# When the spread inverse denominators are turned in the second attention

**Profile.** The page is one execution under the profiler, slowest core; times in us unless marked ns, Lnnn a source line. Parts: engine busy times, 40 slices in busy tenths (PEclk is TensorE's granted clock), DMA queues, the critical chain, the costliest instruction groups (busy, mean ns, idle before and its releaser), DMA issues. The chain is left out here.

```text
span 682.0 us, 12362 instructions
## 1 busy us (share of the span) xinstructions
PE 656.8 (96%) x4078; PEld 445.1 (65%) x4079; DVE 391.9 (57%) x980; ACT 307.5 (45%) x581; POOL 192.2 (28%) x216
## 2 busy tenths in 40 slices
PE   8999999999999999889999799999999999999994
PEld 7777677777674433477877545656555777777773
DVE  4788877878833633889988549222343444444431
ACT  3454345345345556567777532011343444444530
POOL 3100000000000000696676201663023233333334
PEclk9999999999999999999999799999999999999998
DMA  9771000000016000000084200332563676767653
GB/s 293 207 231 47 0 1 0 0 0 0 1 39 209 0 1 9 1 2 3 2 320 177 91 1 16 118 118 85 164 170 51 168 180 178 177 177 177 154 117 38
DMA packets 54109, 63.50 MB, mean 93 GB/s; under 512 B 11394, under 2 KB 38100, under 8 KB 54066
## 3 DMA queue, kind: packets, MB, share of 16 engines
q1 hardware_dynamic: 46146, 52.68, 23.8%
q0 software_dynamic: 7920, 10.27, 8.9%
HBM read 46.12 MB, written 16.65 MB: 92 GB/s over the span
## 5 line engine op out<-in xcount | busy, mean ns | idle before, releaser
L623 PE MATMUL ps<-middle,work 128*128 128x256 f32 (+5 forms) x856 | 173.4, 411 | 1.2 <-ACT work L1398 0.8
L623 PEld LDWEIGHTS ps<-middle,work 128*128 128x128 f32 (+1 forms) x856 | 113.0, 163 | 49.2 <-issue 30.2
L1398 ACT ACTIVATE work<-ps 128x512 f32<-128x512 f32 (+3 forms) x189 | 79.8, 461 | 141.7 <-PE ps L626 130.9
L581 POOL DMA_INDIRECT out_rows<-masks x43 | 67.4, 1568 | 141.9 <-DMA out_rows<-masks 56.7
L623 PE MATMUL ps<-work,late 128*32 128x128 f32 (+2 forms) x928 | 101.2, 315 | 0.0
L623 PEld LDWEIGHTS ps<-work,late 128*32 128x32 f32 (+1 forms) x928 | 82.9, 148 | 20.8 <-issue 12.5
L626 PE MATMUL ps<-consts_sb,work 128*128 128x128 f32 (+1 forms) x520 | 75.6, 275 | 2.9 <-DVE work L1890 2.5
L623 PE MATMUL ps<-early,late 128*128 128x512 f32 (+2 forms) x192 | 77.8, 608 | 0.3 <-ACT early L1548 0.3
L623 PE MATMUL ps<-late,work 32*128 32x154 f32 (+2 forms) x528 | 75.8, 396 | 1.1 <-DVE work L2206 1.0
L626 PEld LDWEIGHTS ps<-consts_sb,work 128*128 128x128 f32 (+1 forms) x520 | 60.7, 140 | 19.1 <-issue 12.5
L520 POOL TENSOR_TENSOR rstd<-var_eps,minus_half 128x4 f32<-128x4 f32 (+1 forms) x11 | 14.3, 1304 | 200.5 <-DVE var_eps L1902 200.4
(11 more groups left out here) (256 smaller groups left out, 904.1 us busy)
## 6 DMA issues: line engine op xcount, KB each, us to landing
late<-in_w SPq DMA_DIRECT2D x36, 512.0 KB, 4.4
early<-in_w SPq DMA_DIRECT2D x16, 512.0 KB, 10.8
expert_rows<-work SPq DMA_DIRECT2D x34, 130.0 KB, 2.5
work<-expert_rows SPq DMA_DIRECT2D x34, 130.0 KB, 3.0
middle<-in_w SPq DMA_DIRECT2D x8, 512.0 KB, 7.7
out_rows<-x_rows SPq DMA_DIRECT2D x4, 512.0 KB, 3.0
x_rows<-in_x SPq DMA_DIRECT2D x2, 768.0 KB, 10.7
late<-in_ws SPq DMA_DIRECT2D x3, 512.0 KB, 4.0
```

The source lines that it names most:

```text
L581: pool.indirect_dma_start(out[:, :], bass.IndirectOffsetOnAxis(ap=index, axis=0), rows, None, compute_op=ALU.add).then_inc(q["e_add"], 16)
L623: return nc.tensor.matmul(o, l, r, start=start, stop=stop, **kw)
L1398: return nc.scalar.activation(o, i, ACT.Copy)
```

**Timings so far.**

| what | us |
|---|---|
| median of 3 runs | 682.02 (681.75 to 685.6) |
| the profiled execution | 683.79 |
| its span | 682.0 |
| TensorE busy | 656.8 (96%) |
| VectorE busy | 391.9 (57%) |
| ScalarE busy | 307.5 (45%) |
| GpSimd busy | 192.2 (28%) |

**Reference program.**

```python
q = (tgt @ Wq.T).reshape(b, t, H, HD).transpose(0, 2, 1, 3)
k = (src @ Wk.T).reshape(b, s, H, HD).transpose(0, 2, 1, 3)
v = (src @ Wv.T).reshape(b, s, H, HD).transpose(0, 2, 1, 3)
scores = jnp.einsum('bhtd,bhsd->bhts', q, k) / np.sqrt(HD)
scores = jnp.where(mask, scores, -jnp.inf)
attn = jax.nn.softmax(scores, axis=-1)
out = jnp.einsum('bhts,bhsd->bhtd', attn, v)
...
x = x + jnp.tanh(g_xattn[0]) * _L0_xattn_ref(...)
x = x + jnp.tanh(g_ffn[0]) * _L0_ffn_ref(...)
x = x + jnp.tanh(g_xattn[1]) * _L1_xattn_ref(ctx_1024, _layernorm(x, axis=-1), ...)
x = x + jnp.tanh(g_ffn[1]) * _L1_ffn_ref(_layernorm(x, axis=-1), ...)
```

**Change tried.** The turned inverses get functions and a place of their own: `inverses` on TensorE writes the second half of bank 6, between the transposes of the first and the second group of probabilities, and `ev_inverses` on ScalarE copies 256 columns out of it. `columns1` and `ev_columns` keep the rows alone. VectorE takes a tile's reciprocals at the end of the step before, ahead of `norm_stats`. `turned_at` and `widened_at` give the counts to wait for.

```diff
+        def turned_at(n):
+            return n + 1 if isinstance(n, int) and n < 3 else 2 * n - 2
+        def widened_at(j):
+            return j + T + 1 if isinstance(j, int) and j > T - 4 else 2 * j + 5
...
-            def columns1(i, k, x=True, a=True):
+            def columns1(i, k):
...
-                if a:
-                    pe.wait_ge(q["a_wide"], n - 2)
-                    for m in range(KD):
-                        last = tr(ps[:, 7, D + P * m:D + P * m + P],
-                                  wide[:, 8 * m:8 * m + 8, :].rearrange("p h e -> p (h e)"))
                 last.then_inc(q["a_tx"], 1)
+            def inverses(i, k):
+                t = 2 * i + k
+                pe.wait_ge(q["a_wide"], t + 1)
+                for m in range(KD):
+                    last = tr(ps[:, 6, D + P * m:D + P * m + P],
+                              wide[:, 8 * m:8 * m + 8, :].rearrange("p h e -> p (h e)"))
+                last.then_inc(q["a_tx"], 1)
...
             def projection(i, k):
                 n = 2 * i + k
-                pe.wait_ge(q["a_xt"], n + 1)
                 pe.wait_ge(q["a_att"], n - 2)
+                after(pe, q["a_res"], n - 3)
...
             def step1(i, k, p1=True, p2=True, nxt=True):
                 scores1(i, k)
-                if nxt or p2:
-                    columns1(i, k + 1, nxt, p2)
+                if nxt:
+                    columns1(i, k + 1)
                 if p1:
-                    trans_p(i, k - 1, "a", "_exp", (0, 1))
+                    trans_p(i, k - 1, "a", "_exp", (0,))
+                if p2:
+                    inverses(i, k - 2)
+                if p1:
+                    trans_p(i, k - 1, "a", "_exp", (1,))
...
+            def ev_inverses(i, k):
+                t = 2 * i + k
+                act.wait_ge(q["a_tx"], widened_at(t))
+                act.wait_ge(q["a_qm"], t + 3)
+                copy(xa[:, KD:2 * KD, :].rearrange("p k t -> p (k t)"), ps[:, 6, D:2 * D]).then_inc(q["a_xt"], 1)
...
                 if p2:
-                    widen(i, k + 1)
-                if nxt or p2:
-                    ev_columns(i, k + 1, nxt, p2)
+                    widen(i, k - 2)
+                if nxt:
+                    ev_columns(i, k + 1)
                 if p1:
-                    ev_pt(i, k - 1, "a", (0, 1))
+                    ev_pt(i, k - 1, "a", (0,))
+                if p2:
+                    ev_inverses(i, k - 2)
+                if p1:
+                    ev_pt(i, k - 1, "a", (1,))
...
             def step1(i, k, last=False):
-                recip1(i, k - 2)
                 soft(i, k, "a", lambda: att1(i, k - 2))
                 res1(i, k - 2, last)
+                recip1(i, k - 1)
                 norm_stats(tile_of(i, k - 2))
```

More of the change, by code:

```diff
@@ L943, in _ @@
             pe.wait_ge(q["f_a4"], 12)
-            def columns1(i, k, x=True, a=True):
+            def columns1(i, k):
                 n = 2 * i + k
-                after(pe, q["a_q"], n if x else T)
-                if a:
-                    after(pe, q["a_res"], n - 3)
-                if x:
-                    pe.wait_ge(q["a_xn"], n + 1)
-                    for m in range(KD):
-                        last = tr(ps[:, 7, P * m:P * m + P], xn[k % 2][:, P * m:P * m + P])
-                if a:
-                    pe.wait_ge(q["a_wide"], n - 2)
-                    for m in range(KD):
-                        last = tr(ps[:, 7, D + P * m:D + P * m + P],
-                                  wide[:, 8 * m:8 * m + 8, :].rearrange("p h e -> p (h e)"))
+                after(pe, q["a_q"], n)
+                after(pe, q["a_res"], n - 3)
+                pe.wait_ge(q["a_xn"], n + 1)
+                for m in range(KD):
+                    last = tr(ps[:, 7, P * m:P * m + P], xn[k % 2][:, P * m:P * m + P])
+                last.then_inc(q["a_tx"], 1)
+            def inverses(i, k):
+                t = 2 * i + k
+                pe.wait_ge(q["a_wide"], t + 1)
+                for m in range(KD):
+                    last = tr(ps[:, 6, D + P * m:D + P * m + P],
+                              wide[:, 8 * m:8 * m + 8, :].rearrange("p h e -> p (h e)"))
                 last.then_inc(q["a_tx"], 1)
@@ L965, in queries @@
                 n = 2 * i + k
-                pe.wait_ge(q["a_xt"], n + 1)
+                pe.wait_ge(q["a_xt"], turned_at(n))
                 for o in range(2):
@@ L1029, in keep_warm @@
                     mm(ps[:, bank, 0:2 * P], fw1[:, 0, 0:P], fw1[:, 0, :])
-            columns1(0, 0, a=False)
+            columns1(0, 0)
             pe.wait_ge(q["f_res"], 3)
@@ L1036, in _ @@
             scores1(0, 0)
-            columns1(0, 1, a=False)
+            columns1(0, 1)
             pe.wait_ge(q["f_tanh"], 11)
@@ L1044, in _ @@
             scores1(0, 1)
-            columns1(1, 0, a=False)
+            columns1(1, 0)
             pe.wait_ge(q["f_res"], 4)
@@ L1058, in _ @@
                     pe.wait_ge(q["f_res"], n + 2)
-                trans_p(0, n - 1, "a", "_exp", (0, 1))
+                trans_p(0, n - 1, "a", "_exp", (0,))
+                inverses(0, n - 2)
+                trans_p(0, n - 1, "a", "_exp", (1,))
                 queries(0, n + 1)
@@ L1094, in _ @@
             trans_p(TB - 1, 1, "a", "_exp", (0,))
-            columns1(TB - 1, 3, x=False)
+            inverses(TB - 1, 0)
             pe.wait_ge(q["a_exp"], T + 1)
@@ L1103, in _ @@
             pe.wait_ge(q["a_pt"], 3 * T)
-            columns1(TB - 1, 4, x=False)
+            inverses(TB - 1, 1)
             router_xt(1, 2)
@@ L1636, in _, with ev_columns @@
             act3(5, 6)
-            def ev_columns(i, k, x=True, a=True):
+            def ev_columns(i, k):
                 n = 2 * i + k
-                c0, c1 = (0 if x else KD), (2 * KD if a else KD)
-                act.wait_ge(q["a_tx"], n + 1)
+                act.wait_ge(q["a_tx"], turned_at(n))
                 after(act, q["a_qm"], n)
-                copy(xa[:, c0:c1, :].rearrange("p k t -> p (k t)"), ps[:, 7, P * c0:P * c1]).then_inc(q["a_xt"], 1)
+                copy(xa[:, 0:KD, :].rearrange("p k t -> p (k t)"), ps[:, 7, 0:D]).then_inc(q["a_xt"], 1)
             def widen(i, k):
-                n = 2 * i + k
-                act.wait_ge(q["a_rden"], n - 2)
-                act.wait_ge(q["a_tx"], n)
+                t = 2 * i + k
+                act.wait_ge(q["a_rden"], t + 1)
+                if not isinstance(t, int) or t > 0:
+                    act.wait_ge(q["a_tx"], widened_at(t - 1))
                 copy(wide, spread(rden[:], 2, [P, H, HD])).then_inc(q["a_wide"], 1)
+            def ev_inverses(i, k):
+                t = 2 * i + k
+                act.wait_ge(q["a_tx"], widened_at(t))
+                act.wait_ge(q["a_qm"], t + 3)
+                copy(xa[:, KD:2 * KD, :].rearrange("p k t -> p (k t)"), ps[:, 6, D:2 * D]).then_inc(q["a_xt"], 1)
             def ev_q(i, k):
@@ L1686, in columns_norm @@
                                      bias=nmr[:, at]).then_inc(q["a_xn"], 1)
-            ev_columns(0, 0, a=False)
+            ev_columns(0, 0)
             last_tanh(0)
@@ L1691, in _ @@
             last_tanh(1)
-            ev_columns(0, 1, a=False)
+            ev_columns(0, 1)
             nc.scalar.activation(gw[:, 2:3], mhalf[:, 0:1], ACT.Exp)
@@ L1706, in _ @@
             ev_pt(TB - 1, 1, "a", (0,))
-            widen(TB - 1, 3)
-            ev_columns(TB - 1, 3, x=False)
+            widen(TB - 1, 0)
+            ev_inverses(TB - 1, 0)
             ev_pt(TB - 1, 1, "a", (1, 2))
-            widen(TB - 1, 4)
+            widen(TB - 1, 1)
             def ev_router(o, bank):
@@ L1718, in _ @@
             ev_router(0, 0)
-            ev_columns(TB - 1, 4, x=False)
+            ev_inverses(TB - 1, 1)
             ev_router(1, 2)
@@ L2204, in att1 @@
                 dve.wait_ge(q["a_pv"], t + 1)
-                dve.wait_ge(q["a_xt"], t + 4)
+                dve.wait_ge(q["a_xt"], widened_at(t))
                 v.tensor_tensor(xa[:, KD:2 * KD, :], ps[:, 6, 0:D].rearrange("p (m t) -> p m t", m=KD),
@@ L2245, in step1_out @@
                     variances(norms)
-                recip1(0, n - 2)
                 soft(0, n, "a", lambda: between(0, n - 2, norms))
@@ L2249, in step1_out @@
                 res1(0, n - 2)
+                recip1(0, n - 1)
                 norm_stats(tile_of(0, n - 2))
+            recip1(0, 0)
             for n in range(2, 2 + len(LATE_ROWS)):
@@ L2254, in _ @@
             variances(8)
-            recip1(5, -2)
             soft(5, 0, "a", lambda: between(5, -2, 8))
             res1(5, -2)
+            recip1(5, -1)
             norm_stats(tile_of(5, -2))
@@ L2265, in _ @@
             step1(TB - 1, 0)
-            recip1(TB - 1, -1)
             variances(9)
```

**Predicted.** The prediction took TensorE as nearly always occupied in the second attention and bounding later stages. Gains of 1.6 + 2.1 = 3.7 us, less 0.3 us, left some 3.4 us of 682.0: 678.6 us, range 675.8 to 682.0.

**After the run.** The kernel now needs 0.59% less time.

The kernel takes 678.03 us at the median of 8 runs (677.11 to 680.5); the kernel before took 682.25 us (681.61 to 685.6, 8 runs). The ratio is 0.9941, with a 95% interval of 0.9922 to 0.9959: faster by 0.6%. The profiled execution took 677.41 us, its span is 675.5 us.

The account below looks back on a forecast made before the run.

Parts of the forecast that it names:

- TensorE's one regular wait: Second attention: TensorE waits for the widened inverses, 6.3 us over 13 waits; four transposes put ahead would remove it.
- the 0.30 us of the step that the prediction read: One second-attention step: TensorE stands 0.30 us before loading the inverses, a wait the change was to remove.
- the eight steps that write feed-forward rows: Second attention, VectorE nearly full: 0.2 us kept in each of eight steps, 1.6 us in all.
- 0.3 us once for VectorE's wait: Reciprocal moved ahead of the row statistics: perhaps 0.3 us lost once, where VectorE waits for the denominators.
- six later steps: Second attention, where VectorE waits 0.65 us besides: 0.35 us kept in each of six steps, 2.1 us in all.
- ScalarE's extra copy: Joint copy split into two of 256 columns: one more ScalarE instruction per step, 0.2 us, mostly hidden in its waits.
- The other side that the prediction named: ScalarE's extra copy on the path, output's multiply behind two evictions: 14 x 0.2 us, giving 684.8 us.

**Why the prediction was right, and where its terms were off.**

The prediction was 678.6 us, in a range of 675.8 to 682.0 us; the kernel took 678.03 us. In what follows the stage is 13 steps of the second attention, from VectorE's first maximum of tile 2 to that of tile 15, the last tile. Point by point:

**The cause.** It said that TensorE's one regular wait in the second attention, for the inverses that ScalarE widens, goes away when four transposes of probabilities stand ahead of it. That is the main cause. The wait fell from 6.3 us over 13 times to 2.2 us over 3, and the stage from 77.62 to 74.69 us. With the place and the copy of its own alone, the reciprocals left where they were, the stage was 74.27 us, so these two bring 3.35 us without the third part of the change; with everything but the place it was 75.86 us. They belong together: with the new place but one joint copy for rows and inverses the stage took 81.06 us, since the queries then waited 9.6 us in all for their columns. The wait was less regular than the 0.30 us of the step that the prediction read: before the change ten waits were 0.21 to 0.42 us, and three, in steps where the reciprocals came late, were 0.93 to 1.37 us. The three that remain, of 0.35 to 1.40 us, stand again where the reciprocals come late.

**Sums of the steps.** It took 1.6 us from the eight steps that write feed-forward rows, less 0.3 us once for VectorE's wait, and 2.1 us from six later steps. The eight steps fell from 48.94 to 47.34 us, 1.60 us with the losses inside, where 1.3 us was forecast. But 0.2 us in each step it was not: three gained 0.36 to 0.78 us, four moved by 0.13 us or less, and the first lost 0.35 us. The sum came out near by luck. The later ones were mis-sized: there are five in the stage, and they fell from 28.68 to 27.35 us, 1.33 us. Three of them gained 0.35 to 0.48 us, but the first lost 0.13 us. All told the stage gave 2.93 us, where the sum with a sixth later step was 3.4 us.

**The reciprocal ahead of the row statistics.** It was priced as a loss of 0.3 us, once, where VectorE waits for the denominators. There are three such places, in the steps of tiles 2, 6 and 10, and the prediction had one. Against the change with the reciprocals put back behind the statistics these steps took 0.34, 0.38 and 0.52 us longer. The steps right behind them took 0.25 to 0.28 us less, so that with the small rest 0.42 us was lost in the stage. VectorE's timeline of the kernel after shows the third place, in the first step without a feed-forward row:

```profile
347.02 0.48 DVE L2242 SCALAR_TENSOR_TENSOR x_rows<-ps,gates,x_rows 128x256 f32<-128x256 f32 x1
348.65 0.25 DVE L2226 RECIPROCAL rden<-den 128x16 f32<-128x16 f32 x1 [1.14 <-POOL den L570]
348.82 0.37 DVE L1907 BATCH_NORM_STATS2 stats<-x_rows 128x6 f32<-128x256 f32 x1
349.11 0.77 DVE L2041 TENSOR_REDUCE maxes<-ps 128x8 f32<-128x616 f32 x1
```

VectorE stands 1.14 us for GpSimd's denominators with the row statistics still to do. With the reciprocals put back behind the statistics this step took 5.57 us instead of 6.09. The prediction also gave the earlier reciprocals no part in the gain. By themselves they shorten the stage by 1.36 us, because widening then starts early enough in the late steps; beside the new place they are no longer needed.

**ScalarE's extra copy.** It was estimated at 0.2 us a step, mostly hidden. The kernel after has 13 more ScalarE copies, 202 against 189, and their busy time is 81.5 us against 79.8, so 1.7 / 13 = 0.13 us each. The rows of the pages of the kernel before and of the kernel after:

```profile
L1398 ACT ACTIVATE work<-ps 128x512 f32<-128x512 f32 (+3 forms) x189 | 79.8, 461 | 141.7 <-PE ps L626 130.9
L1414 ACT ACTIVATE work<-ps 128x512 f32<-128x512 f32 (+1 forms) x202 | 81.5, 442 | 134.3 <-PE ps L634 123.8
```

ScalarE's idle time ahead of these copies fell from 141.7 to 134.3 us: the copy went into time in which ScalarE waited for TensorE. The other side that the prediction named, this copy on the path because the output's multiply waits for it, did not come about: that multiply waited for ScalarE once in the stage, for 0.2 us.

**What the prediction left out.** The medians differ by 4.2 us and the stage by 2.93 us. That the median came within 0.6 us of the forecast is thus in part luck: the steps gave less than forecast, and something outside them gave more. TensorE's clock is one candidate. In the 53 runs of the kernel before that were timed beside the experiments, TensorE's mean granted clock over the whole run lay between 0.989 and 0.996. At a mean clock of 0.996 its median was 680.4 us (6 runs) and that of the kernel after 677.4 us (2 runs); at 0.995, 681.9 (7 runs) and 678.8 us (2 runs). These pairs stand 3.0 and 3.1 us apart, near the stage's 2.93 us. But at the other three levels that both kernels reached, with one run of the kernel after at each, they stand 1.3 us (0.991), 3.0 us (0.992) and 4.2 us (0.994) apart, so this does not show the clock as the cause. In the two profiled executions the time from tile 15's first maximum to VectorE's last addition to the rows was 17.39 us before and 14.66 us after. When TensorE's idle time of 2.4 us behind tile 15 was filled with matmuls of no use in both kernels, the clock held in both traces, and these times agreed within 0.15 us: there the difference was the clock. The stages again differed by 2.95 us, but the medians by 5.3 us. So the stage's 2.9 us are shown as the change's work; the further 1.3 us are not settled.

**What to carry to other kernels.**

Where an engine works through a fixed list and waits in each step for a small operand that another engine is still making, put ready work of the same stage ahead of it; but first look at what shares its way out. Here the new order cost 3.4 us as long as a joint copy tied the operand to one that is needed earlier; with a copy of its own it gained 2.9 to 3.4 us.

A change in several parts can have a part that pays alone and costs beside the others, as the earlier reciprocals did here: alone they shortened the stage by 1.36 us, beside the other two parts they lengthened it by 0.42 us. So count the stage with each part taken back. Where single runs spread by more than the gain, the length of a stage between two like instructions tells more than the total: with and without the matmuls of no use behind it, the stage came out the same within 0.05 us in both kernels.

**What the runs showed of the hardware.**

TensorE's clock behind an idle time of one length was not the same in every trace. Behind some 2.4 us of idle time it fell in five of the six kernels that were traced without matmuls put there, and held in the sixth, the change itself. In the kernels before and after, four weight loads took 1.35 us and the next 32 took 1.48 us before, where they took 0.73 and 0.81 us after; the granted clock of the stretches was 0.54 and 1.00. The time from tile 15's first maximum to VectorE's last addition to the rows was 2.7 us longer at the fallen clock, and 14.80 us instead of 17.39 us when the idle time was filled and the clock held. The timeline of the kernel before:

```profile
382.85 1.35 PEld L623 LDWEIGHTS ps<-late,work 128*128 128x128 f32 x4 [0.99 <-ACT work L1398]
...
384.86 1.48 PEld L623 LDWEIGHTS ps<-work,late 128*32 128x32 f32 x32 [0.65 <-issue]
```

And of the kernel after:

```profile
379.15 0.73 PEld L631 LDWEIGHTS ps<-late,work 128*128 128x128 f32 x4 [0.99 <-DVE work L2233]
...
380.21 0.81 PEld L631 LDWEIGHTS ps<-work,late 128*32 128x32 f32 x32 [0.33 <-issue]
```

The Trainium skill, "TensorE: Matmul & The Clock Gate", in "Part 1: The HAM clock gate (the "warmup" mystery)", states two levels of the clock for this gate, 1.2 and 2.4 GHz, and that what TensorE did before decides which one holds. The traces agree on the levels: loads of one kind take either about 0.18 or about 0.34 us each, the granted clock from 383 to 389 us of the kernel before is 0.50, and a stretch at 0.54 is a mean over both levels.

The Trainium skill, "PSUM — Partial Sum Buffer", in "PSUM bank collisions raise a hardware error", says that two engines must not touch one bank in the same 32 partitions at once, whichever columns they use. No run here shows such a collision. It fits what the own bank allows: in the kernel after, ScalarE's copy of the rows from bank 7 starts at 354.47 us, and TensorE loads the inverses, which go to bank 6, at 354.60 us, while that copy runs.
